# Eight products of constants on TensorE at the end of every edge step of a graph and expert kernel

## What was changed

At the end of the narrow branch of the edge step, behind the last placing product, TensorE's program issues eight products of the 128 x 128 identity with the first 512 columns of a weight matrix into a PSUM bank. Nothing waits for them, they wait for nothing, they raise no semaphore, and their result is overwritten before anything reads that bank.

```diff
@@ constants @@
+FILL = 8
@@ gather_step of TensorE, branch wide == 0 @@
                         partial(q)
                         place_quad(q - 1)
                     place_quad(QUADS - 1)
+                    for _ in range(FILL):
+                        nc.tensor.matmul(psA[0][:, :], ident[:, :], w1[:, 0, 0:512], start=True, stop=True)
                 with pe.If(wide == 1):
```

## What the kernel has to compute

```python
def gnn(features, edge_src, edge_dst, edge_weight, W, b):
    msgs = features[edge_src] * edge_weight[:, None]
    agg = jax.ops.segment_sum(msgs, edge_dst, num_segments=12500, indices_are_sorted=True)
    return jnp.einsum('ni,oi->no', agg, W) + b

def ffn(xf, W1, b1, Wg, bg, Wd, bd):
    H = jax.nn.gelu(xf @ W1 + b1, approximate=False)
    probs = jax.nn.softmax(H @ Wg + bg, axis=-1)
    assign = jnp.argmax(probs, axis=-1)
    out = jnp.zeros_like(xf)
    for e in range(8):
        y = H @ Wd[e] + bd[e]
        out = out + jnp.where((assign == e)[:, None], probs[:, e:e + 1] * y, 0.0)
    return out

x = x + gnn(layernorm(x), src, dst, edge_weight, W, b)
x = x + ffn(layernorm(x), W1, b1, Wg, bg, Wd, bd)
```

## The kernel as it stood

| | |
|---|---|
| time, median of 3 runs | 2821.4 us (2820.88 to 2826.32) |
| profiled execution: its time, its span | 2826.35 us, 2824.4 us |
| mean granted TensorE clock | 0.756 of full speed |
| busy: TensorE matmul, weight load | 2004.1 us (71%), 1299.4 us (46%) |
| busy: VectorE, ScalarE, GpSimd | 1161.8 us (41%), 444.6 us (16%), 1848.0 us (65%) |
| matmul instructions in the records | 10526 |

### Profiler output for the unedited kernel

One profiled execution on the slowest core, in us unless ns is written; L12 is line 12 of the kernel. 1 busy time (PEld: TensorE's weight loads), 2 busy tenths in 40 slices (PEclk: granted clock), 3 DMA queues, 4 the chain that ended last, 5 costly groups with the idle time before them and its releaser, 6 DMA issues.

```text
span 2824.4 us, 40719 instructions
## 1 busy us (share of the span) xinstructions
PE 2004.1 (71%) x10526; PEld 1299.4 (46%) x10527; DVE 1161.8 (41%) x3507; ACT 444.6 (16%) x847; POOL 1848.0 (65%) x1988
## 2 busy tenths in 40 slices
PE   0245676766767667677667677666677768999998
PEld 0123343443434334344334344433344447888887
DVE  8532443434434334344344344344443464333332
ACT  7000011000111000110001110001100102444342
POOL 0777777777777777777777777777777103555553
PEclk9995667666766666766666766667766889999999
DMA  9434444444444444444444444444444253555553
GB/s 390 151 103 118 147 147 140 119 141 147 147 147 117 132 148 148 149 137 122 140 148 147 149 124 126 149 147 148 147 117 132 86 179 127 182 185 176 182 185 126
DMA packets 153598, 420.31 MB, mean 149 GB/s; under 512 B 33320, under 2 KB 67499, under 8 KB 150880
## 3 DMA queue, kind: packets, MB, share of 16 engines
q0 software_dynamic: 100032, 300.27, 35.8%
q1 hardware_dynamic: 53536, 119.73, 11.3%
HBM read 328.02 MB, written 92.82 MB: 149 GB/s over the span
## 4 chain that ended last, share of the span: by engine, by line
POOL 45%; PE 30%; issue 18%; DVE 2%; DVEq 2%; DMA 2%; ACT 0%; SPq 0%; POOLq 0%; ACTq 0%
POOL big L387 45%; PE psH L557 5%; PE psA L638 3%; PE psE L638 3%; PE psH L638 3%; PE psG L638 3%; PE psE L507 3%; PE psR L499 1%; DVEq L301 1%; DMA src_i<-in_srcT 1%; PE psA L578 1%; PE psG L499 1%; PE psA L535 1%; PE psH L628 1%; PE psA L628 1%
## 5 line engine op out<-in xcount | busy, mean ns | idle before, releaser
L387 POOL DMA_INDIRECT big<-xn_table,src_i x1664 | 1615.6, 971 | 581.8 <-issue 580.0
L507 PEld LDWEIGHTS psE<-place,parts 128*128 128x128 f32 x1664 | 371.6, 319 | 388.7 <-DVE parts L853 222.4
L507 PE MATMUL psE<-place,parts 128*128 128x64 f32 x1664 | 430.2, 425 | 140.9 <-DVE parts L853 140.9
L499 PE MATMUL psR<-big,sel_narrow 128*32 128x256 f32 x1664 | 216.0, 610 | 435.1 <-DMA big<-xn_table,src_i 242.0
L557 PE MATMUL psH<-xn2T,w 128*128 128x512 f32 x800 | 407.0, 668 | 63.2 <-issue 62.5
L450 ACT ACTIVATE hidT<-psH,b 128x512 f32<-128x512 f32 x200 | 137.5, 688 | 1652.3 <-PE psH L557 1652.3
L557 PEld LDWEIGHTS psH<-xn2T,w 128*128 128x128 f32 x800 | 170.0, 216 | 269.8 <-issue 267.6
L499 PEld LDWEIGHTS psR<-big,sel_narrow 128*32 128x32 f32 x1664 | 41.5, 137 | 468.9 <-issue 456.7
L864 DVE TENSOR_TENSOR place<-iota,shift_f 128x256 f32<-128x256 f32 x104 | 44.3, 426 | 466.1 <-issue 466.1
L499 PE MATMUL psG<-big,sel_narrow 128*32 128x256 f32 x1664 | 215.2, 607 | 0.0
L860 DVE TENSOR_TENSOR big<-psE,big 128x128 f32 x416 | 121.6, 292 | 190.3 <-PE psE L507 190.3
(11 more groups left out here) (194 smaller groups left out, 2246.9 us busy)
## 6 DMA issues: line engine op xcount, KB each, us to landing
row_table<-rows SPq DMA_DIRECT2D x25, 2064.0 KB, 8.0
big<-xn_table,src_i POOLq DMA_INDIRECT x1664
big<-in_x SPq DMA_DIRECT2D x10, 1280.0 KB, 17.5
xn_table<-big SPq DMA_DIRECT2D x10, 1280.0 KB, 13.2
big<-in_x SPq DMA_DIRECT2D x25, 512.0 KB
row_table<-big SPq DMA_DIRECT2D x25, 512.0 KB, 3.9
big<-in_Wd SPq DMA_DIRECT2D x8, 1024.0 KB, 12.0
hidT<-in_dstT SPq DMA_DIRECT2D x2, 840.0 KB, 30.5
```

Of the source, the lines that this page charges most:

```text
L387: nc.gpsimd.indirect_dma_start(out=xring[:, h * STEP_TILES + j, :], out_offset=None, in_=xn_dram[:, :], in_offset=bass.IndirectOffsetOnAxi ...
L499: mm = nc.tensor.matmul(psQ[q % 2][j * LANES:(j + 1) * LANES, 0:C], sel_narrow[:, t, :], xring[:, t, :], start=True, stop=True)
L507: mm = nc.tensor.matmul(psE[q % 2][:, k * NARROW:(k + 1) * NARROW], parts[:, q % 2, k * P:(k + 1) * P], place[:, q, :], start=True, stop=True)
```

## Timing with the edit

The edit cost 1.2% of the run time.

The changed kernel takes 2857.1 us (median of 6 runs, 2851.05 to 2859.22) against 2822.98 us for the kernel before on the same chip: ratio 1.0116, 95% interval 1.0103 to 1.0129, so 34 us or 1.2% slower. The spans of the two profiled executions, 2854.3 and 2824.4 us, differ by 29.9 us. The mean granted TensorE clock rose from 0.756 to 0.925.

The account below looks back on a forecast made before the run. GpSimd's gathers were taken to bound the edge stage at 84 us a group; with the products TensorE needs 36 + 15 + 3.16 x 12 = 89 us, 5 us more, some 80 us over the whole: 2900 us, between 2817 and 3140.

Parts of the forecast that it names:

- What bounds the stage before: Edge stage: GpSimd's 1664 gathers set the pace, some 84 us for the 4.16 edge steps between two group steps.
- 81 of 84 us: Edge stage before the change: TensorE's group step and edge steps fill about 81 us of GpSimd's 84, little slack.
- 6.9 us for the products of a step: Edge step: the 16 added matmuls, at 0.43 us each at full clock, take 6.9 us.
- the issue behind a step covered by them: Behind each edge step: 2 to 3 us of issue can pass while the added products run.
- 5 us instead of 8 for an edge step at full clock: Edge step without its added products: 5 instead of 8 us at full clock, limited by VectorE's copies.
- a group step that starts warm: Group step: 2 us less because the products lift the clock before it, giving roughly 36 us.
- case in which the clock doesn't hold: Edge stage: every step takes 17 us and the time passes 3300 us; no separate chance given.
- excess of TensorE over GpSimd for one group: Edge stage, per group: TensorE's 36 + 15 + 3.16 x 12 = 89 us against GpSimd's 84, so 5 us.
- 1.3 us for a gather: GpSimd in the edge stage: each gather takes about 1.3 us, 20 to 21 us for an edge step.
- the other case that the prediction named: Warm edge step with products takes only 11 us, TensorE keeps ahead; 2815 to 2825 us; chance of the same time 0.17.

## Review

### Why the prediction had the direction right and the size too large

The main cause of the 34 us: with eight products at the end of each edge step, TensorE needs 86.5 us on average for a group step and the 4.16 edge steps up to the next, and GpSimd's gathers for the same edge steps take 84.9 us. TensorE became the engine that sets the edge stage. With ten products the span grew by a further 154 us, with four the time was that of before (2820.6 us), and with half of the gathers left out the changed kernel fell only from 2857 to 2810 us.

- **What bounds the stage before.** The prediction said that the gathers on GpSimd do. Right: with half of them left out, the kernel without the products falls from 2825 to 2664 us. It also read from one group that TensorE is busy for 81 of 84 us. That slack was too small: with half of the gathers left out a group takes TensorE 36.5 + 8.8 + 3.16 x 11.0 = 80.1 us, 4.8 us under the gathers' 84.9. The misreading didn't enter the sum, since the new work was set against GpSimd's pace and not against the old work.
- **What the products cost and give back.** The prediction put 6.9 us for the products of a step, the issue behind a step covered by them, 5 us instead of 8 for an edge step at full clock, and a group step that starts warm. All of that is in the trace: 6.92 us, no issue between the products and the next step, 4.71 us, and 5.15 us for the first 12 matmuls of the hidden layer where they took 7.33. The Trainium skill, in the table at the head of "TensorE: Matmul & The Clock Gate", gives TensorE a queue of 64 instructions. The trace agrees in so far as TensorE's sequencer was done with the next step's loads and branches (951.1 to 955.1 us) before the 16 queued matmuls had ended (at 958.06 us).
- **The clock.** The prediction's case in which the clock doesn't hold and the time passes 3300 us didn't come: from 280 us on, the first group step with a hidden layer, to the end of the edge stage the granted clock stayed at 1.00 from one edge step to the next and fell only in the idle time behind a group step. In the nine edge steps ahead of that it fell six times in or just behind a wait of TensorE's, four of them waits for gathers.
- **The term that was mis-sized** is the excess of TensorE over GpSimd for one group, a small difference of two large sums. The prediction had 36 + 15 + 3.16 x 12 = 89 us against 84, 5 us, and 80 us over the stage. The means of the trace give 35.0 + 14.8 + 3.16 x 11.6 = 86.5 us for TensorE; and the gathers of the kernel before ran from 76.9 to 2199.4 us, 2122.5 / 1664 = 1.276 us each, 84.9 us for 4.16 x 16 of them. (The prediction's 1.3 us for a gather holds the 75 us in which GpSimd sat idle before the first one; the 84 us of the prediction stand for 1.26 us.) That leaves 1.6 us. Every rounding went the same way: 1.3 us from a step at full clock of 12 instead of 11.6, 1.0 from the group step, 0.2 from the step behind it, 0.9 from the gathers. How close it was shows in the other case that the prediction named: with a step at full clock of 11 us the sum is 84.6 us, just under the gathers'.

The starts of the first and the last of the 24 group steps that begin with the hidden layer right behind an edge step show the excess over the stage directly, first in the kernel before, then in the changed one (start, duration, what):

```profile
273.06 7.75 PE L557 MATMUL psH<-xn2T,w 128*128 128x512 f32 x12 [2.86 <-issue]
2227.34 6.82 PE L557 MATMUL psH<-xn2T,w 128*128 128x512 f32 x12 [2.43 <-issue]
...
279.89 5.31 PE L560 MATMUL psH<-xn2T,w 128*128 128x512 f32 x12
2260.84 5.31 PE L560 MATMUL psH<-xn2T,w 128*128 128x512 f32 x12
```

TensorE is 6.8 us late at the first, which is about the products of one step, and 33.5 us late at the last: 26.7 us in 23 groups, 1.2 us each (the sum of means gives 1.6 because it spreads the edge steps evenly over all 25 groups). The loss isn't made evenly. The 17 groups with four edge steps took 84.5 us where they took 81.7, so TensorE fell 2.9 us further behind in each; the five with five edge steps took 96.6 us where they took 101.9, and there it caught up, since an edge step at full clock, 11.6 us, is far shorter than the 20.4 us of its gathers. (The last, with two edge steps, added 4.2 us.)

GpSimd's last gather is issued at 2208.3 us instead of 2198.5, 10 us later, about what it waited for TensorE (10.3 us); TensorE's last matmuls of the stage begin at 2310.9 us instead of 2278.9, 32 us later. So two thirds of the loss appear as a tail behind the last gather, and yet it was built up over the whole stage.

Granted clock of the changed kernel by stretch (length, busy time of PE, PEld, DVE, ACT, POOL, then granted clock, DMA share and GB/s):

```profile
1010.00:1012.00 2.00, 0.62 (x12) 0.13 (x4) 0.00 (x0) 0.42 (x1) 1.60 (x2) 1.00 1.03 423
1012.00:1014.00 2.00, 0.00 (x0) 0.00 (x0) 0.00 (x0) 0.00 (x0) 1.39 (x3) 0.65 1.04 413
...
1016.00:1022.00 6.00, 5.06 (x29) 3.20 (x29) 3.88 (x11) 0.00 (x0) 4.48 (x6) 0.50 0.50 157
...
1024.00:1026.00 2.00, 2.00 (x3) 0.80 (x3) 0.00 (x0) 0.00 (x0) 1.68 (x2) 0.50 0.39 107
1026.00:1028.00 2.00, 2.00 (x5) 0.76 (x4) 0.42 (x1) 0.00 (x0) 1.39 (x3) 0.94 0.29 90
...
1031.00:1066.00 35.00, 34.65 (x194) 17.19 (x193) 15.20 (x42) 0.00 (x0) 26.46 (x29) 1.00 0.36 103
```

The first two rows are the idle time behind the group step, in which the clock falls; the edge step behind it runs at 0.50, the products raise the clock again by 1028, and three edge steps with their products then run at 1.00. The cold start costs 14.7 - 10.5 = 4.2 us in this group (10.5 us is the same stretch of a step at full clock, from its first placing product at 970.81 to 981.32), more than the 1.6 us by which TensorE's mean sum stands above the gathers.

### What to carry to other kernels

When work is added to an engine that waits for another, first set its new time for one period against the pace of the engine that it waits for, both from many periods of the trace, because the price is only the difference, and a rounding of half a microsecond in each step, 2 us in a group here, is more than that difference was. Look at groups of each length: the long ones here gave back a part of what the short ones lost. Work that keeps TensorE's clock up can pay for itself (four products per step cost nothing here, and eight cost 34 us of the 792 us that they ran), but not where another engine sets the pace: there a faster edge step turns into waiting. Leave half of the slower engine's work out, once with the change and once without, and the two times show what the change costs by itself.

### What the runs showed of the hardware that was not expected

The same matmuls of an edge step ran for its whole length at either level of the clock. Before the change TensorE was busy for 7.90 of 8.00 us in an edge step and stayed at half clock:

```profile
1017.00:1025.00 8.00, 7.90 (x48) 4.66 (x48) 4.16 (x12) 0.00 (x0) 6.17 (x7) 0.50 0.34 98
```

After the change the same matmuls ran at full clock from 1043.2 to 1048.0 us:

```profile
1043.20:1048.00 4.80, 4.68 (x50) 2.98 (x50) 3.76 (x11) 0.00 (x0) 3.58 (x5) 1.00 0.39 109
```

It isn't so in every step: in the one that begins at 162.64 us of the changed kernel, behind a wait for a gather, the granted clock is 0.50 up to 165.5 us and 0.90 on average from there to 168.5, while these matmuls alone ran.

With four products the clock fell from 1.00 to 0.50 within a wait of 2.87 us for a gather, and the matmuls behind it ran at half clock:

```profile
1038.05 1.08 PE L500 MATMUL psR<-big,sel_narrow 128*32 128x256 f32 x8 [2.87 <-DMA big<-xn_table,src_i]
```

And VectorE's register load behind a group step (line 302 in the chain) took 3.63 us on average (2.48 to 4.69 over 24 groups) with all gathers and eight products, as in the kernel before (3.66 us); 3.07 us (2.20 to 3.96) with half of the gathers and 3.23 us with ten products. Why it takes less there wasn't tried.
